# Three small attentions and an MLP as one stream of attention units, with projections, norms and weight splits between the units

**Profile.** How to read it: one execution, slowest core, us unless ns; L and a number is a source line. 1 busy time by engine, 2 the same in 40 slices (tenths; PEclk the granted TensorE clock), 3 DMA queues, 4 the chain that set the end, 5 groups by cost and what they waited for, 6 DMA issues and landing times.

```text
span 2181.8 us, 41915 instructions
## 1 busy us (share of the span) xinstructions
PE 1979.9 (91%) x13256; PEld 1655.7 (76%) x13256; DVE 1462.8 (67%) x3921; ACT 1303.2 (60%) x3525; POOL 557.9 (26%) x679
## 2 busy tenths in 40 slices
PE   7989769879868899999899999789999989999987
PEld 5645455555447799898699999688899978999977
DVE  4767666858765666666666666666666666666665
ACT  4858547838742666666466666436666646666642
POOL 2000020030002333334133333204333323333311
PEclk8979968888889899999999999999999999999999
DMA  5110042024010200101010010010100000010000
GB/s 158 40 40 0 5 112 70 0 67 110 20 41 22 71 23 20 38 19 31 9 40 20 20 38 20 6 56 21 39 19 28 30 20 21 28 31 19 24 1 20
DMA packets 58448, 76.37 MB, mean 35 GB/s; under 512 B 6081, under 2 KB 51409, under 8 KB 58322
## 3 DMA queue, kind: packets, MB, share of 16 engines
q1 hardware_dynamic: 58322, 74.83, 12.0%
HBM read 48.59 MB, written 1.05 MB: 23 GB/s over the span
## 4 chain that ended last, share of the span: by engine, by line
PE 57%; DVE 6%; ACT 3%; issue 1%; POOL 0%; ACTq 0%
PE PS L1361 16%; PE PS L1377 9%; PE PS L1390 8%; PE PS L1301 8%; PE PS L1275 7%; PE PS L1290 4%; PE PS L1466 2%; PE PS L1348 1%; DVE vr_lo L1803 1%; ACT vr_hi L1519 1%; DVE gb_lo L1921 1%; DVE gb_hi L1932 1%; PE PS L1395 0%; PE PS L1450 0%; DVE kf L1749 0%
## 5 line engine op out<-in xcount | busy, mean ns | idle before, releaser
L636 ACT ACTIVATE pr<-sm,nmax 128x256 f32<-128x256 f32 x512 | 253.5, 500 | 55.4 <-DVE nmax L707 55.4
L1540 ACT ACTIVATE shared<-PS,nmaxb 128x257 f32<-128x257 f32 x512 | 238.2, 472 | 80.0 <-DVE nmaxb L1836 80.0
L1669 POOL TENSOR_TENSOR shared<-shared,rsb 128x512 f32<-128x512 f32 x256 | 266.8, 1042 | 0.0
L1527 ACT ACTIVATE pT_hi<-PS 128x512 fp32r<-128x512 f32 x256 | 153.1, 598 | 146.3 <-PE PS L1290 145.0
L1667 POOL TENSOR_TENSOR p_key<-shared,rsb 128x2 f32 (+1 forms) x256 | 49.4, 193 | 627.7 <-DVE rsb L1841 627.7
L554 PE MATMUL PS<-ident,pr 128*128 128x128 f32 x1024 | 186.5, 310 | 13.7 <-ACT pr L636 11.2
L1814 DVE TENSOR_TENSOR pT_lo<-PS,pT_hi 128x512 fp32r<-128x512 f32 x256 | 175.1, 684 | 21.9 <-ACT pT_hi L1527 21.8
L1836 DVE TENSOR_REDUCE nmaxb<-PS 128x2 f32<-128x514 f32 x256 | 175.0, 683 | 0.1
L1377 PE MATMUL PS<-pT_hi,vr_hi 128*128 128x256 f32 x512 | 156.3, 305 | 14.3 <-DVE vr_lo L1803 8.8
L554 PEld LDWEIGHTS PS<-ident,pr 128*128 128x128 f32 x1024 | 119.2, 152 | 59.5 <-issue 30.4
L541 PE MATMUL PS<-k_st,q_st 32*128 32x256 f32 (+1 forms) x512 | 141.9, 363 | 24.7 <-DVE smul L716 14.0
(11 more groups left out here) (255 smaller groups left out, 6000.8 us busy)
## 6 DMA issues: line engine op xcount, KB each, us to landing
stage_k<-in_wk SPq DMA_DIRECT2D x32, 256.0 KB, 3.2
stage_v<-in_wv SPq DMA_DIRECT2D x32, 256.0 KB, 4.5
stage_q<-in_wq SPq DMA_DIRECT2D x32, 256.0 KB, 4.3
stage_o<-in_wo SPq DMA_DIRECT2D x32, 256.0 KB, 2.7
q_st<-q_hi SPq DMA_DIRECT2D x48, 128.0 KB, 2.6
q_st<-q_lo SPq DMA_DIRECT2D x48, 128.0 KB, 2.7
k_st<-k_hi SPq DMA_DIRECT2D x48, 128.0 KB, 2.7
k_st<-k_lo SPq DMA_DIRECT2D x48, 128.0 KB, 2.8
```

The lines of the kernel that those rows point to most:

```text
L636: e = nc.scalar.activation(pr[:, i % 4, qt * S:(qt + 1) * S], sm[:, i % 3, qt * S:(qt + 1) * S], ACT.Exp, bias=nmax[:, i % 4, qt:qt + 1], ...
L1540: e = nc.scalar.activation(pb[:, sl, qt, 0:S + 1], PS[:, 2 * (s % 2) + qt, 0:S + 1], ACT.Exp, bias=nmaxb[:, sl, qt:qt + 1], accum_out=sumb ...
L1669: nc.gpsimd.tensor_tensor(pb[:, sl, :, 0:S], pb[:, sl, :, 0:S], rsb[:, sl, :].unsqueeze(2).to_broadcast([P, 2, S]), ALU.mult).then_inc(nor ...
```

**Timings so far.**

| | before |
|---|---|
| time, median of 3 | 2193.16 us |
| the profiled execution | 2183.57 us, span 2181.8 us |
| PE busy / DVE busy / ACT busy / POOL busy | 1979.9 / 1462.8 / 1303.2 / 557.9 us |
| mean granted TensorE clock | 0.943 |
| share of the chain that ended last, PE | 57% |

**Computes.**

```python
# L0
scores = einsum('bkgld,bksd->bkgls', q, k) * scale + encoder_attention_mask
out = softmax(scores) @ v;  x = out @ Wo + bo + hidden_state
x = (x - mu) * rsqrt(var + 1e-6) * gamma + beta
# L1, twice: attention over itself (ltor_mask), then over the context (cross_mask)
h = layernorm(x, ln_s, ln_b);  q, k, v = projections
scores = einsum('bhqd,bhkd->bhqk', q, k) / sqrt(16)
scores = scores * mask - 10000.0 * (1.0 - mask)
x = x + (softmax(scores) @ v) @ w_o + b_o
# L1, then
x = x + gelu(layernorm(x, ln3_s, ln3_b) @ w1 + b1) @ w2 + b2
```

**Change tried.** The three attentions and the MLP become one block. UNITS lists all 256 units with the batch outside the head groups: for each attention, for each batch, for each half of the columns. Four units that run together are now four groups of heads of one batch, and the value matmuls write their 32 rows at the place where they belong, so the placement matmuls are gone. 128 units are of the first attention, 64 of either of the others. Every other piece of work is a side job of one batch with a step number at which each engine does it, after its part of the units of that step: projections, the output projection, transposes, fc1 and fc2. Side jobs use banks 6 and 7, and more in the tail. The stacked layout is made by a write to a scratch in HBM for each batch and five loads for each half batch, with three buffers. The hardware loop is gone: every step is its own code. Norms are done for each batch, with the square root as logarithm and exponential; the normalising and the low parts of h and of the weights are on GpSimd. In the first attention VectorE takes 3 copies of 8 out of PSUM, before 5 of 8.

```diff
-        unit = [(g, b, j) for g in range(4) for j in range(G) for b in range(B)]
-        last = [(g + 1) * B * G - 1 for g in range(4)]
-
-
-        LX = 2
-        LT, LC, LV = LX + 1, LX + 2, LX + 3
-        STEPS = U + LV + 5
...
+    scr = nc.dram_tensor("scr", (B, 2, 32, 4, 4, S), F32).ap()
+    HDS, GS = (8, 16, 16), (4, 2, 2)
+    UNITS = [(a, b, m, j, g) for a in range(3) for b in range(B) for m in range(2) for j in range(GS[a]) for g in range(4)]
+    U = len(UNITS)
+    GROUPS = [(a, b, m) for a in range(3) for b in range(B) for m in range(2)]
+    GI = {x: i for i, x in enumerate(GROUPS)}
+    LASTU = {x: max(i for i, u in enumerate(UNITS) if u[0:3] == x) for x in GROUPS}
+    U0 = sum(u[0] == 0 for u in UNITS)
+    LX, LT, LC, LV = 2, 3, 4, 5
...
+    def evac_on_v(u):
+        return u < U0 and u % 8 in (0, 3, 6)
...
+    side(-9, "bv", 0)
+    side(-8, "bv", 1)
+    side(-7, "cturn", 0)
+    side(-6, "k", 0, 0)
+    side(-5, "xturn", 0)
+    side(-4, "q", 0, 0)
+    side(-3, "v", 0, 0)
+    for b in range(1, B):
+        s0 = 1 + 10 * (b - 1)
+        side(s0, "cturn", b)
+        side(s0 + 2, "xturn", b)
+        side(s0 + 4, "k", 0, b)
+        side(s0 + 6, "q", 0, b)
+        side(s0 + 8, "v", 0, b)
+    OUT_AT, TURN_LN, QKV_AT = 12, (25, 19, 19), (29, 27)
+    for a in range(3):
+        for b in range(B):
+            e = end_of(a, b)
+            side(e + OUT_AT, "out", a, b)
+            if (a, b) != (2, 3):
+                side(e + TURN_LN[a], "turn", a, b)
+            if a < 2:
+                for i, kind in enumerate("kqv"):
+                    side(e + QKV_AT[a] + 2 * i, kind, a + 1, b)
+    T0 = U + LV + 1
+    for f in range(FT):
+        side(T0 + f if f < 6 else T0 + f + 1, "g", 0, f)
+    side(T0 + 9, "fc2", 0)
+    side(T0 + 13, "turn", 2, 3)
+    side(T0 + 14, "fc2", 1)
+    for f in range(FT):
+        side(T0 + 16 + f, "g", 1, f)
+    side(T0 + 25, "fc2", 2)
+    side(T0 + 27, "fc2", 3)
+    side_pe.sort()
+    STEPS = T0 + 32
...
+            def spill(a, b):
+                sp.wait_ge(ring_free, max(JOB["k", a, b], JOB["q", a, b]) + 1)
+                if a:
+                    for m in range(2):
+                        gp = GI[a - 1, b, m]
+                        sp.wait_ge(stack_ld[gp % NS], 80 * (gp // NS + 1))
+                for m in range(2):
+                    for g in range(4):
+                        sp.dma_start(scr[b, m, :, :, g, :],
+                                     qk[32 * g:32 * g + 32, :, m, :].bitcast(F32)).then_inc(scr_st[b][m], 16)
+
+            def stacks(gi):
+                a, b, m = GROUPS[gi]
+                if gi >= NS:
+                    sp.wait_ge(score_done, LASTU[GROUPS[gi - NS]] + 1)
+                sp.wait_ge(scr_st[b][m], 64 * (a + 1))
+                for part, kinds in ((0, slice(0, 2)), (1, slice(0, 4, 3)), (3, slice(2, 4))):
+                    sp.dma_start(st[part:P:4, gi % NS].bitcast(F32),
+                                 scr[b, m, :, kinds]).then_inc(stack_ld[gi % NS], 16)
...
+                for x, kd in ((0, 2), (1, 1)):
+                    sp.dma_start(st[2:P:4, gi % NS, x].bitcast(F32),
+                                 scr[b, m, :, kd]).then_inc(stack_ld[gi % NS], 16)
...
+            for s in range(-9, STEPS):
+                if 0 <= s < U:
+                    a, b, m, j, g = UNITS[s]
+                    gi = GI[a, b, m]
+                    if j == 0 and g == 0:
+                        t.wait_ge(stack_ld[gi % NS], 80 * (gi // NS + 1))
+                    if s >= 2:
+                        if s - 2 < U0:
+                            t.wait_ge(max_done, s - 1)
+                        else:
+                            t.wait_ge(mul_done, s - 1 - U0)
+                    kr = 4 * HDS[a]
+                    rows = slice(kr * j, kr * (j + 1))
+                    for qt in range(2):
+                        mm = nc.tensor.matmul(PS[:, s % 2, qt * S:(qt + 1) * S], st[rows, gi % NS, 0, g, qt * P:(qt + 1) * P],
+                                              st[rows, gi % NS, 1, g, :], start=True, stop=True)
+                    mm.then_inc(score_done, 1)
+                i = s - LT
...
+                i = s - LV
+                if 0 <= i < U and i % 4 == 3:
+                    a, b, m, j, _ = UNITS[i]
+                    gi = GI[a, b, m]
+                    hd = HDS[a]
+                    if j == 0:
+                        t.wait_ge(ring_free, JOB["v", a, b] + 1)
+                        if gi >= 2:
+                            t.wait_ge(o_mul, gi - 1)
+                    t.wait_ge(pt_a, n_a(i))
+                    if n_v(i):
+                        t.wait_ge(pt_v, n_v(i))
+                    for tt in range(2):
+                        for g in range(4):
+                            kv = 4 * m + g if a == 0 else 8 * m + 2 * g + j
+                            w0 = 32 * kv + 32 - hd - hd * j
+                            mm = nc.tensor.matmul(PS[32 * g:32 * g + 32, 4 + gi % 2, 0:S], v_win[:, b, tt, w0:w0 + 32],
+                                                  pt[:, (i - 3 + g) % 8, tt * S:(tt + 1) * S],
+                                                  start=(j == 0 and tt == 0), stop=(j == GS[a] - 1 and tt == 1))
+                    mm.then_inc(pv_done, 1)
...
-                            if s == last[g] + LV + 5:
-
-                                t.wait_ge(o_mul, m * 4 + (b0("o_mul") + g + 1))
-                                for b in range(B):
-                                    mm = nc.tensor.matmul(PS[32 * g:32 * g + 32, 4 + b // 2, (b % 2) * S:(b % 2 + 1) * S],
-                                                          ident[:, 32 * b:32 * b + 32], of_sb[:, g % 2, :],
-                                                          start=True, stop=True)
-                                mm.then_inc(o_placed, 1)
...
+                for job in PE_AT.get(s, ()):
+                    run(job)
...
+                if s == 20:
+                    weight_hi(0, 3)
+                if s in (36, 38, 40):
+                    weight_hi(1, (1, 0, 2)[(s - 36) // 2])
+                if s == 144:
+                    weight_hi(1, 3)
+                if s in (161, 163, 165):
+                    weight_hi(2, (1, 0, 2)[(s - 161) // 2])
+                if s == 206:
+                    weight_hi(2, 3)
...
+            def before_turn(a, b):
+
+                if HLO_N["turn", a, b] > 1:
+                    g.wait_ge(ring_full, JOB[HLO_ORDER[HLO_N["turn", a, b] - 2]] + 1)
+                w = 1 if a == 0 else 0
+                normalise(a, b, w, xn)
+                g.wait_ge(sl_xn, 2 * (LN_N[a, b, w] + 1))
+                bias_rows(a + 1, b)
...
-    small_ln(1, 1)
-    small_attention(1, 16, False, h_hi, h_lo, io["ltor"], False)
-    small_ln(2, 2)
-    small_attention(2, 16, False, ctx_hi, ctx_lo, io["cross"], True)
```

More of the change, by code:

```diff
@@ L173, in ln_root @@
[L173 to L188, removed]
@@ L205, in ring_take @@
[L205 to L226, removed]
@@ L254, in program @@
     gb_rows = sbt(small, "gb_rows", [P, 2, D])
+    b2s_row = sbt(small, "b2s_row", [P, D])
     sel = sbt(small, "sel", [16, 2, P])
[L256 to L265, removed]
@@ L300, in program @@
[L300 to L304, removed]
+    ones = sbt(small, "ones", [P, P])
+    xn = sbt(small, "xn", [P, 2, D])
+    thf = sbt(small, "thf", [P, DT, S])
+    o_t = sbt(small, "o_t", [P, 2, 2, S], F32R)
+    of_sb = sbt(small, "of_sb", [P, 2, S])
+    rx_sb = sbt(small, "rx_sb", [P, 2, S])
+    rt_sb = sbt(small, "rt_sb", [16, 2, S])
@@ new lines, in program @@
+    sums = sbt(small, "sums", [P, 2, 2, 16])
+    rsum = sbt(small, "rsum", [P, 2, 2, 16])
+    nmax = sbt(small, "nmax", [P, 4, 2])
+    pace = sbt(small, "pace", [P, 8])
+    pause_s = sbt(small, "pause_s", [P, 1])
+    lns = sbt(small, "lns", [P, RT])
+    mask = sbt(small, "mask", [P, 2, 2, S])
+    mask_add = sbt(small, "mask_add", [P, 2, 2, S])
+    scope = ExitStack()
+    ctx_rows = sbt(scope, "ctx_rows", [P, RT, D])
+    scope.close()
+    scope = ExitStack()
+    mws1 = sbt(scope, "mws1", [P, DT, F])
@@ new lines, in program @@
+    scope.close()
+    mw1l = sbt(small, "mw1l", [P, DT, F], F32R)
+    scope = ExitStack()
+    wst = sbt(scope, "wst", [P, 4, DT, D])
+    scope.close()
+    mw1h = sbt(small, "mw1h", [P, DT, F], F32R)
+    scope = ExitStack()
+    w_h = [sbt(scope, f"w{k}_hi", [P, DT, D], F32R) for k in "qkv"] + [wo_hi]
+    w_l = [sbt(scope, f"w{k}_lo", [P, DT, D], F32R) for k in "qkv"] + [wo_lo]
+    scope.close()
+    mw2h = sbt(small, "mw2h", [P, FT, D], F32R)
+    hole = sbt(small, "hole", [P, 2, DT, D])
@@ new lines, in program @@
+    scope = ExitStack()
+    qk = sbt(scope, "qk", [P, 4, 2, S], F32R)
+    scope.close()
+    scope = ExitStack()
+    mws2 = sbt(scope, "mws2", [P, FT, D])
+    scope.close()
+    mw2l = sbt(small, "mw2l", [P, FT, D], F32R)
+    scope = ExitStack()
+    st = sbt(scope, "st", [P, NS, 2, 4, S], F32R)
+    v_win = sbt(scope, "v_win", [P, B, 2, 528])
```

(240 more changed lines are left out.)

1072 lines of the change are left out of this document (444 added, 628 removed).

**Estimate beforehand.** The prediction priced the unit stream on TensorE: 393 - 53 + 120 = 460 us. With start 27 and drain and MLP 65 that made 552, 155 under 706.9; big layers unchanged, 2193 - 155 = 2038 us, range 1995 to 2085.

**Effect.** Run time went down by 5.2%.

| | before | after |
|---|---|---|
| time, median | 2193.4 us (4 runs, 2184.21 to 2205.63) | 2079.38 us (4 runs, 2074.99 to 2084.09) |
| span of the profiled run | 2181.8 us | 2082.3 us |
| mean granted TensorE clock | 0.943 | 0.956 |
| PE / DVE / ACT / POOL busy | 1979.9 / 1462.8 / 1303.2 / 557.9 us | 1930.8 / 1427.7 / 1321.5 / 654.3 us |

The kernel became faster: ratio 0.9477, 95% interval 0.9424 to 0.953. That is 114 us by the medians and 99.5 us between the two profiled runs, of which the one before (2183.57 us) lies just under the four timed ones and the one after (2084.09 us) is the slowest of its four. The forecast was 155 us less and 2038 us, with a range of 1995 to 2085 us.

The account below looks back on a forecast made before the run.

Parts of the forecast that it names:

- the sum: Small attentions and their MLP: start 27, stream 460, drain and MLP 65 us, together 552 us against 706.9 before.
- The placement matmuls, forecast at 53 us: TensorE in the stream of units: the placement matmuls go, taking off 52.7 us.
- 393 us of pure units: Streams of the three attentions: 128 units at 1.40 us and 128 at 1.67 us, 180 + 213 us.
- 120 us for TensorE's side work: Added to the stream: three passes each for q, k and output, 121 us; with the values about 120 us remain.
- slack in the slower pace of the later attentions pays for the stalls: Second and third attention: stalls of in-order queues add nothing to the stream's 460 us.
- k was taken to cost TensorE as much as q: Side work on TensorE: three passes of 12.1 us for q and as much for k.
- The start, forecast at 27 us instead of "about 45": Start of the small layers, before the stream of units: should need 27 us instead of about 45.
- The fear behind the forecast's other side: Each of 24 groups waits 8 us for its HBM write and stacked loads: 190 us lost, 2230 us; slower 0.05.
- Drain and MLP, forecast at 65 us: End of the small layers, after the stream of units: drain and MLP should need about 65 us.

**Why the prediction was right, and where its sum was off.**

The direction and the range were right: 2079.38 us against a forecast of 2038 us and a range up to 2085 us, so the result lies near the upper end. The gain was 114 us where 155 us were forecast. In the profiled runs the small layers and their MLP took 607.4 us where the sum had 552: 13 us of the miss lie in the start, 40 in the stream of units and 2 in the drain and the MLP.

**The main cause of the gain.** Two parts of the change make up nearly all of it. First, the units of the next attention run on while the last batch of the one before goes through its output projection, norm and projections. With only this taken back, by 36 steps without units behind the first and the second attention, the kernel took 2127.15 us, 47.8 us more. Second, the placement matmuls, which moved each group's result to its head's rows, are gone. With 96 matmuls of the same width put back (50.5 us of TensorE's time, 52.7 us before) it took 2138.3 us, 58.9 us more, though its profiled run shows only 44.0 us. These were matmuls of 8 or 16 rows ahead of the scaling of the results, not the old ones at their old place, so a part of their price may be their place in the chain. With both taken back the kernel took 2186.55 us, 107.2 us more, ratio to the kernel before 0.9979 (0.9941 to 1.0018). The sum of the two alone, 107 us, is nearly the 114 us. All other parts of the new order, the projections of single batches, GpSimd's norms, a drain and MLP of 67 instead of 90 us and units slowed by the side work, cancel out to within that interval, some 13 us; none of them was measured alone.

**The placement matmuls, forecast at 53 us.** This term was right within the measurement: 44 us between the profiled runs, 59 us by the medians, 71 us by the ratios to the kernel before.

**The seams filled, but side work not free.** The forecast took 393 us of pure units, took off 53 us and added 120 us for TensorE's side work, together 460 us from first unit to last. The trace has 500.4 us. The step that fell short is "slack in the slower pace of the later attentions pays for the stalls". From 40 to 541 us TensorE was busy 464 us, close to the 460 of the sum, and idle 37 us: the stalls were not paid for. In a stretch of 274 us of the later attentions TensorE is busy 248.5 us, VectorE 244.7 us and ScalarE 229.8 us, and the side work takes time on all three, where it was priced on one only. With half a mask product left out, 34 us less on VectorE alone, the kernel took 2065.67 us, 13.7 us less; with 192 matmuls added, 121.6 us more on TensorE, it took 2223.05 us, 143.7 us more. That speaks for TensorE as the nearer limit, held up now and then by the others; no run took work off TensorE alone.

Two terms of the sum were off in ways that partly cancel, so that 464 us lies so near to 460 is in part luck. The 393 us were read in windows in which the granted clock was 1.00, while the units of the kernel before took 452.0 us between the same marks, breaks in the middle of the attentions included, and the stream of the changed kernel ran at 0.92 and 0.88. And k was taken to cost TensorE as much as q, about 36 us each, with 49 us for the output, 121 us in all. The trace before has 35.1 us for q, 28.2 for k and 47.2 for the output, 110.5 us; after, in matmuls of 256 columns and not 512, it has 41.2, 48.1 and 34.8, together 124.1 us.

**GpSimd's lower parts and norms, left out of the sum.** The sum took them as free on GpSimd. VectorE's instruction that adds the mask and takes the maximum (the max instruction) has both inputs in SBUF in the later attentions. Its mean went from 421 to 531 ns and its busy time from 98.1 to 126.4 us, 28.3 us more of VectorE; the same instruction with one input in PSUM, in the first attention, stayed at 420 ns. One of the long ones in the timeline of VectorE, after:

```profile
408.34 1.49 DVE L1017 CUSTOM_DVE_ANT_0 sm<-smul,mask_add 128x256 f32<-128x256 f32 x1
```

and GpSimd at that moment:

```profile
408.15 1.40 POOL L833 TENSOR_TENSOR h_lo<-thf,h_hi 128x512 fp32r<-128x512 f32 x1 [4.40 <-DVE h_hi L897]
```

It began 0.19 us after GpSimd's instruction and ended 0.28 us after it. The Trainium skill, "SBUF — State Buffer", section "Who interferes with whom", says that a VectorE instruction with two SBUF inputs contends with a GpSimd instruction that reads SBUF, and that the order of issue decides which of the two is blocked. For this pair the trace agrees, with 1.49 us for 0.42 us.

It does not agree for every GpSimd instruction that reads SBUF. Of the 27 max instructions of more than 0.6 us, 26 began while GpSimd ran an instruction on two tensors of SBUF (low parts, bias rows, scale and shift); of the 42 that began while it normalised a batch or made the added mask, with one tensor read, none took more than 0.55 us. The 27th began beside the scaling of a weight, also with one tensor read, and took 0.82 us; why is open. GpSimd and VectorE some 8 us earlier:

```profile
398.72 2.82 POOL L782 TENSOR_SCALAR xn<-X,moments,rstd 128x256 f32<-128x256 f32 x2 [17.23 <-DVE rstd L964]
400.86 0.42 DVE L1017 CUSTOM_DVE_ANT_0 sm<-smul,mask_add 128x256 f32<-128x256 f32 x1
```

So in this trace the low parts and the additions cost VectorE nearly all of that time, and the subtraction and scaling of the norms cost it none. With most of GpSimd's work in these attentions cut to 8 columns the mean fell to 471 ns and the kernel took 2062.99 us, 16.4 us less. How much of this is VectorE no longer held up and how much are GpSimd's results coming earlier is not separated.

**The start, forecast at 27 us instead of "about 45".** Neither number was right: the first exponential starts at 40.5 us before and at 40.1 us after, so this term took off 18 us that the change did not bring. The projections of the first batch are ready at 21.6 us, but then come the write to HBM and the stacked loads on one queue. SyncE's timeline, with the time it takes to issue each:

```profile
21.66 5.21 SPq L380 DMA_DIRECT2D scr<-qk  x8
26.91 0.59 SPq L396 DMA_DIRECT2D bo_rows<-in_sbo  x1
...
29.44 1.85 SPq L389 DMA_DIRECT2D st<-scr  x3
31.33 1.40 SPq L392 DMA_DIRECT2D st<-scr  x2
```

and TensorE's first score:

```profile
38.49 1.22 PE L575 MATMUL PS<-st 32*128 32x256 f32 x4 [17.39 <-DMA st<-scr]
```

Eight writes take 5.2 us to issue, five small loads 2.5 us (the first of them is shown), and TensorE goes on some 6 us after the last of the five stacked loads was issued. The fear behind the forecast's other side, 8 us of such waiting for each of 24 groups, did not come true: TensorE waited once for a stacked load in the whole stream, here.

**Drain and MLP, forecast at 65 us.** Measured 66.9 us.

**What to carry to other kernels.**

When work is moved into the gaps of a pipelined stream, take its price on every engine that is nearly full in that stretch, here three at 84 to 91%, and not only on the busiest: 124 us of pauses between the attentions were removed and 48 us came back as slower units. Extra matmuls that only move results to another partition are worth designing away even where TensorE seems to have slack; here 50.5 us of them cost 44 to 71 us, by how one compares the runs. Read the pace of a stream over its whole length and not from its best window: here the window had 1.40 us a unit and the whole first attention 1.62. Work put on GpSimd isn't free for VectorE where the instructions of both read two tensors of SBUF, so look at the longest duration of such a group beside its shortest.

**What the runs showed of the hardware that was not expected.**

With much more work on TensorE its granted clock was lower. The mean over the whole kernel was 0.956 to 0.960 in the four runs of the changed kernel, 0.932 to 0.944 with 96 matmuls added and 0.918 to 0.921 with 192. From 262 to 536 us the clock was 0.88 in the changed kernel, 0.83 with 96 added and 0.78 with 192. From 40 to 262 us it was 0.92, 0.89 and 0.81, but it was 0.89 and 0.96 there in two runs with the same work in that stretch (those with half a mask product, and with most of GpSimd's work, left out later on), so in that stretch only the step to 192 is beyond what runs differ by.

The drop comes in stretches at the lower of the two levels, 1.2 GHz. In the changed kernel most of them follow a short pause; the one from 440 to 457 us, at 0.51, came behind a pause of 1.8 us at 436 us. The engines' windows (columns as above):

```profile
420.00:440.00 20.00, 17.47 (x137) 11.83 (x137) 17.80 (x71) 16.40 (x52) 6.37 (x5) 0.99 0.43 106
440.00:460.00 20.00, 20.00 (x97) 13.52 (x90) 13.98 (x56) 14.98 (x49) 4.04 (x3) 0.58 0.20 67
```

With 192 matmuls added some follow no pause at all: from 65 to 77 us the engine was busy 12.00 of 12 us at a clock of 0.99, and then 13 us went by at 0.50.

```profile
65.00:77.00 12.00, 12.00 (x89) 9.32 (x88) 7.72 (x36) 9.81 (x33) 1.29 (x1) 0.99 0.50 124
77.00:90.00 13.00, 13.00 (x58) 9.50 (x57) 4.55 (x18) 5.30 (x17) 3.47 (x3) 0.50 0.55 171
...
200.00:220.00 20.00, 17.87 (x112) 11.92 (x111) 13.41 (x72) 14.26 (x52) 8.66 (x7) 0.92 0.17 54
220.00:240.00 20.00, 20.00 (x103) 13.36 (x102) 9.09 (x44) 12.24 (x40) 2.01 (x2) 0.57 0.00 0
```

The Trainium skill, "TensorE: Matmul & The Clock Gate", section "What's actually happening", has the lower level follow from an idle engine. By that rule the stretch behind 77 us should have stayed at 2.4 GHz; it did not, and why is open.

In the changed kernel the low stretches cost little: in windows of 4 us under a clock of 0.6 (14 of them) a unit takes 1.8 us in the first attention and 2.0 us in the others, in windows over 0.97 it takes 1.6 and 2.0 us. With 192 matmuls added the same count gives 2.8 and 4.1 us at the low clock, against 1.6 and 2.1 us at the high one; a part of that is that such windows hold the added matmuls.

A count of rows of an fp32 matmul is not a count of matmuls: the 192 added ones of 256 columns gave 384 rows.
